# Local attention with outputs made feature by feature, and the probabilities normalised on GpSimd before their transposition

### Which function is being tuned?

```python
def local_attention(q, k, v):            # b=8, h=16, n=512, d=64, window w=32
    bq = q.reshape(b, h, nw, w, d)
    bk2, bv2 = look(bk), look(bv)        # each window sees itself and the one before
    sim = einsum('bhwie,bhwje->bhwij', bq, bk2) * 8.0
    sim = where(mask, -max, sim)
    attn = softmax(sim, -1)              # 32 queries x 64 keys
    return einsum('bhwij,bhwje->bhwie', attn, bv2).reshape(b, h, n, d)

def attn_layer(x, Wqkv, qs, ksc, Wo):
    q, k, v = split(x @ Wqkv)            # q, k: l2norm, scale per feature, rotation
    return local_attention(q, k, v).transpose(0, 2, 1, 3).reshape(b, n, 1024) @ Wo

for i in range(6):
    x = attn_layer(shift_tokens(x), ...) + x
    x = ffn_layer(shift_tokens(x), ...) + x
```

### What was edited?

The exponentials are summed by VectorE, which also takes the reciprocal, and GpSimd multiplies them by it before TensorE transposes them. The product with the values has its operands exchanged: the values are the stationary side (64 features wide) and 32 columns of transposed probabilities move, so the outputs come feature by feature in PSUM, need no transposition and are copied to `oT` at once. The column of ones goes. TensorE's transposition of the outputs and VectorE's division go. The orders of the slot are changed with it: on VectorE the normalising comes between the norms and the queries, on ScalarE the copy of the outputs comes before that of the probabilities, and in the slots of Gelu VectorE does both copies and TensorE sums the squares first.

```diff
+                def even_p(l, n):                                   # GpSimd
+                    pool.wait_ge(rden_ready, l * U + n + 1)
+                    alone(pool)
+                    pool.tensor_tensor(pe_[:, :, :], pe_[:, :, :], rden[:, :].unsqueeze(2).broadcast_to([128, HALF, 2 * WIN]),
+                                       ALU.mult).then_inc(even_ready, 1)
...
                     if s % PAIRS == 3 and span.live(s) and span.live(s + 5):
                         low_part(l, s // PAIRS + 1)
+                    if span.live(s - 3):
+                        even_p(l, s - 3)
                     if span.live(s):
                         other_part(l, s)
                         add_parts(l, s)
...
                 def copy_ot(l, n):                                  # ScalarE
-                    act.wait_ge(ot_done, l * U + n + 1)
-                    act.activation(flat(oT[:, n % 2, :, :]), t_psum[:, :], ACT.Copy).then_inc(ot_read, 1)
+                    act.wait_ge(pv_done, l * U + n + 1)
+                    act.activation(by_x(oT[:, n % 2, :, :]), ov_psum[:, :, 0:256], ACT.Copy).then_inc(ot_read, 1)
...
+                    if span.live(s - 4) and burst is None:
+                        copy_ot(l, s - 4)
...
-                    if span.live(s - 3):
+                    if span.live(s - 3) and burst is None:
                         copy_pt(l, s - 3)
                     if burst is not None:
+                        if span.live(s):
+                            for part_of in range(3):
+                                root_of(l, s, part_of)
                         act.preload_act_table_set("gelu_and_others")
...
                 def t_p(l, n, span):                                # TensorE
-                    pe.wait_ge(exp_ready, l * U + n + 1)
+                    pe.wait_ge(even_ready, l * U + n + 1)
...
                 def values(l, n, span):
...
-                    for x in range(2):
-                        r = slice(64 * x, 64 * x + 64)
-                        for jj in range(2):
-                            for par in range(2):
-                                for c in range(4):
-                                    at, v_of = (WD + 1) * (2 * jj + par), (v_sh, v_in)[c % 2]
-                                    ins = nc.tensor.matmul(ov_psum[32 * c:32 * c + 32, x, at:at + WD + 1],
-                                                           pT[r, 2 * par + jj, 32 * c:32 * c + 32],
+                    for jj in range(2):
+                        for c in range(4):
+                            at, v_of = 128 * jj + 32 * c, (v_sh, v_in)[c % 2]
+                            for x in range(2):
+                                r = slice(64 * x, 64 * x + 64)
+                                for par in range(2):
+                                    ins = nc.tensor.matmul(ov_psum[64 * par:64 * par + 64, x, at:at + 32],
                                                            v_of[r, hf, 2 * jj + c // 2, 2 * (hp % 4) + par, :],
-                                                           start=True, stop=True)
+                                                           pT[r, 2 * par + jj, 32 * c:32 * c + 32], start=True, stop=True)
                     ins.then_inc(pv_done, 1)
-
-                def t_o(l, n, span):
...
                     if span.live(s - 4):
                         values(l, s - 4, span)
+                    if not after_gelu and span.live(s - 5):
+                        out_proj(l, s - 5)
+                    if gelu and span.live(s):
+                        sum_squares(l, s, span)
                     if span.live(s - 3):
                         t_p(l, s - 3, span)
-                    if not after_gelu and span.live(s - 5):
-                        out_proj(l, s - 5)
-                    if span.live(s):
+                    if not gelu and span.live(s):
                         sum_squares(l, s, span)
-                    if span.live(s - 4):
-                        t_o(l, s - 4, span)
...
-                def outputs(l, n):                                  # VectorE
-                    o = ov_psum[:, :, 0:4 * (WD + 1)].rearrange("p x (s d) -> p x s d", d=WD + 1)
+                def normalise_p(l, n):
+                    dve.wait_ge(exp_ready, l * U + n + 1)
+                    since(dve, even_ready, l * U + n)
+                    dve.tensor_reduce(den[:, :], pe_[:, :, :], AX.X, ALU.add).then_inc(den_ready, 1)
+                    dve.wait_ge(den_ready, l * U + n + 1)
+                    dve.reciprocal(rden[:, :], den[:, :]).then_inc(rden_ready, 1)
...
                         newton(l, s - 1)
+                    if span.live(s - 3):
+                        normalise_p(l, s - 3)
+                    if span.batch(s, 8) is not None and span.live(s - 4):
+                        copy_ot(l, s - 4)
                     if span.live(s - 2):
                         normalise_qk(l, s - 2)
-                    if span.live(s - 4):
-                        outputs(l, s - 4)
+                    if span.batch(s, 8) is not None and span.live(s - 3):
+                        copy_pt(l, s - 3)
+                    if span.live(s):
+                        own_part(l, s)
```

More of the change, by code:

```diff
@@ L772, in program @@
         pT = sb(part, "pT", [128, 4, 128])
-        o_t = sb(part, "o_t", [128, 2, 4, WD])
         oT = sb(part, "oT", [128, 2, 4, 128])
-        v_in = sb(part, "v_in", [128, 2, T, HALF, WD + 1])
-        v_sh = sb(part, "v_sh", [128, 2, T, HALF, WD + 1])
+        v_in = sb(part, "v_in", [128, 2, T, HALF, WD])
+        v_sh = sb(part, "v_sh", [128, 2, T, HALF, WD])
         mx = sb(part, "mx", [128, HALF])
-        rden = sb(part, "rden", [128, 2, 4])
+        den = sb(part, "den", [128, HALF])
+        rden = sb(part, "rden", [128, HALF])
         kept = v_in[:, :, :, :, :].rearrange("p a j h d -> p (a j h d)")[:, 0:B * S].rearrange("p (b s) -> p b s", b=B)
@@ L844, in program @@
         pv_done = sem("pv_done")
+        den_ready = sem("den_ready")
         rden_ready = sem("rden_ready")
-        o_ready = sem("o_ready")
-        ot_done = sem("ot_done")
+        even_ready = sem("even_ready")
         ot_read = sem("ot_read")
@@ L924, in halves, with by_x @@
             return ap.rearrange("p (h t) -> p h t", h=2)
+        def by_x(ap):
+            return ap.rearrange("p (x jj) t -> p x (jj t)", x=2)
         def layer_of(l, b):
@@ L973, in load_out_weights @@
                 def load_out_weights(l, half):
-                    since(sp, ot_done, l * U - 3 + 4 * half)
+                    since(sp, pv_done, l * U - 2 + 4 * half)
                     alone(sp)
@@ L1013, in _ @@
                     load_chunk(0, i)
-                sp.wait_ge(part_ready, 11)
+                sp.wait_ge(part_ready, 10)
                 def slot(l, s, span):
@@ L1062, in _ @@
                 pool.memset(ln_x[:, :, 0:1], 0.0).then_inc(part_ready, 1)
-                pool.memset(v_in[:, :, :, :, WD:WD + 1], 1.0).then_inc(part_ready, 1)
                 pool.memset(v_sh[0:32, :, 0, :, :], 0.0).then_inc(part_ready, 1)
-                pool.wait_ge(part_ready, 5)
+                pool.wait_ge(part_ready, 4)
                 pool.memset(xs_hi[64:128, :, 0:1].bitcast(F32), 0.0).then_inc(part_ready, 1)
                 pool.memset(xs_lo[64:128, :, 0:1].bitcast(F32), 0.0).then_inc(part_ready, 1)
-                pool.wait_ge(part_ready, 7)
+                pool.wait_ge(part_ready, 6)
                 pool.tensor_copy(band[:, 0:64], mask_bf[:, 128:192]).then_inc(part_ready, 1)
                 pool.tensor_copy(band[:, 64:256], mask_bf[:, 128 + 256 + 64:128 + 512]).then_inc(part_ready, 1)
+                pool.wait_ge(part_ready, 8)
+                pool.memset(head_ones[0:64, 0:16], 1.0).then_inc(part_ready, 1)
                 pool.wait_ge(part_ready, 9)
-                pool.memset(head_ones[0:64, 0:16], 1.0).then_inc(part_ready, 1)
+                pool.memset(head_ones[64:128, 16:32], 1.0).then_inc(part_ready, 1)
                 pool.wait_ge(part_ready, 10)
-                pool.memset(head_ones[64:128, 16:32], 1.0).then_inc(part_ready, 1)
-                pool.wait_ge(part_ready, 11)
                 def sine_tables(l):
@@ L1212, in copy_values @@
                     act.wait_ge(v_done, l * U + g + 1)
-                    act.activation(v_in[:, hf, j, :, 0:WD], t_psum[:, :].rearrange("p (h d) -> p h d", d=WD), ACT.Copy).then_inc(v_read, 1)
+                    act.activation(v_in[:, hf, j, :, :], t_psum[:, :].rearrange("p (h d) -> p h d", d=WD), ACT.Copy).then_inc(v_read, 1)
                 def high_part(l, b):
@@ L1260, in _ @@
                 scale_rows(act, 0, [(h, f) for f in (1, 3) for h in range(2)])
-                act.wait_ge(part_ready, 11)
+                act.wait_ge(part_ready, 10)
                 for i in range(2):
@@ L1284, in slot @@
                         act.preload_act_table_set("natural_log_exp_and_others")
-                    if span.live(s):
```

(29 more changed lines are left out.)

### What did one profiled run look like?

One profiled execution on the slowest core, in us unless ns is written; L12 is line 12 of the kernel. 1 busy time (PEld: TensorE's weight loads), 2 busy tenths in 40 slices (PEclk: granted clock), 3 DMA queues, 4 the chain that ended last, 5 costly groups with the idle time before them and its releaser, 6 DMA issues.

```text
span 4025.5 us, 166527 instructions
## 1 busy us (share of the span) xinstructions
PE 3718.3 (92%) x68864; PEld 2418.3 (60%) x68864; DVE 2873.8 (71%) x4194; ACT 2837.4 (70%) x4629; POOL 2597.6 (65%) x1946
## 2 busy tenths in 40 slices
PE   6989968999999999999999999999999999999997
PEld 2444426666666666666666666666666666666664
DVE  5666536777777777777777777777777777777774
ACT  3666656777777777677777777777677777777774
POOL 3212127776787777777776867667777777777672
PEclk6999978999999999999999999999999999999998
DMA  0000016555555555555555555555555555555553
GB/s 30 2 3 3 3 49 179 159 163 154 165 160 160 162 150 161 160 156 164 156 160 152 172 156 159 155 148 168 152 168 157 155 159 165 160 160 161 149 155 97
DMA packets 371435, 548.41 MB, mean 136 GB/s; under 512 B 57696, under 2 KB 268256, under 8 KB 370272
## 3 DMA queue, kind: packets, MB, share of 16 engines
q1 hardware_dynamic: 370272, 537.37, 46.7%
q10 hardware_dynamic: 384, 0.00, 0.0%
HBM read 21.50 MB, written 4.19 MB: 6 GB/s over the span
## 4 chain that ended last, share of the span: by engine, by line
PE 45%; DVE 14%; issue 7%; DMA 6%; ACT 5%; SPq 5%; POOL 3%; DVEq 0%; POOLq 0%; ACTq 0%
PE s_psum L1396 7%; PE ov_psum L1426 5%; DVE qk_t L1588 4%; PE ow_psum L1449 4%; PE qk_psum L1488 3%; SPq L998 3%; PE t_psum L1437 3%; PE ov_psum L1375 3%; PE qk_psum L1499 3%; DMA swapped<-xn 3%; DMA v_sh<-v_in 3%; DVE z L1573 2%; PE qk_psum L1340 2%; PE qk_psum L1342 2%; PE qk_psum L1341 2%
## 5 line engine op out<-in xcount | busy, mean ns | idle before, releaser
L1117 POOL TENSOR_TENSOR swapped<-swapped,rope 128x512 f32<-128x512 f32 x768 | 1124.8, 1485 | 872.1 <-DMA swapped<-xn 861.5
L1588 DVE SCALAR_TENSOR_TENSOR qk_t<-norms,z 128x1024 f32<-128x1024 f32 x384 | 615.3, 1602 | 12.8 <-DMA norms<-rnx 9.0
L1213 ACT ACTIVATE v_in<-t_psum 128x512 f32<-128x512 f32 x384 | 228.2, 594 | 508.2 <-PE t_psum L1364 508.1
L1123 POOL TENSOR_TENSOR z<-z,swapped 128x512 f32<-128x512 f32 x384 | 581.7, 1515 | 0.0
L1595 DVE TENSOR_REDUCE mx<-s_psum 128x8 f32<-128x512 f32 x384 | 265.6, 692 | 370.0 <-PE s_psum L1396 365.3
L1125 POOL TENSOR_TENSOR z<-z,swapped 128x512 f32<-128x512 f32 x384 | 516.7, 1345 | 0.0
L1573 DVE TENSOR_TENSOR z<-qk_psum,rope 128x1024 f32<-128x1024 f32 x384 | 466.3, 1214 | 2.7 <-ACT xn L1178 2.4
L1426 PEld LDWEIGHTS ov_psum<-v_sh,pT 64*32 64x32 f32 x12288 | 324.6, 106 | 204.4 <-issue 204.0
L1178 ACT ACTIVATE xn<-qk_psum 128x1024 f32<-128x1024 f32 x384 | 391.9, 1021 | 72.6 <-PE qk_psum L1342 69.0
L1426 PE MATMUL ov_psum<-v_sh,pT 64*32 64x65 f32 x12288 | 382.6, 220 | 41.3 <-DMA v_sh<-v_in 18.4
L1183 ACT ACTIVATE ln_std<-xn 128x1024 f32<-128x1024 f32 x384 | 407.2, 1061 | 12.2
(11 more groups left out here) (157 smaller groups left out, 8060.2 us busy)
## 6 DMA issues: line engine op xcount, KB each, us to landing
swapped<-xn SPq DMA_DIRECT2D x768, 256.0 KB
norms<-rnx SPq DMA_DIRECT2D x1536, 128.0 KB
v_sh<-v_in SPq DMA_DIRECT2D x384, 195.0 KB
v_sh<-v_in SPq DMA_DIRECT2D x288, 65.0 KB
stage<-in_w_qkv SPq DMA_DIRECT2D x68, 128.0 KB
ln_x<-xres SPq DMA_DIRECT2D x48, 128.0 KB
ln_x<-xres SPq DMA_DIRECT2D x48, 127.8 KB
w_o<-in_w_o SPq DMA_DIRECT2D x12, 256.0 KB, 3.3
```

What stands on the lines that cost most here:

```text
L1117: pool.tensor_tensor(x, x, rope[:, q, 1, :], ALU.mult).then_inc(other_ready, 1)
L1123: pool.tensor_tensor(z[:, k, 0, :], z[:, k, 0, :], swapped[:, k, 0, :], ALU.add).then_inc(z_ready, 1)
L1588: dve.scalar_tensor_tensor(qk_t[:, k, :, WIN:WIN + S], rnb[:, k, :, :], RN_CLAMP, z[:, k, :, :], ALU.max, ALU.mult).then_inc(qk_ready, 1)
```

### How fast was the old version?

| | before |
|---|---|
| median of 3 runs | 4021.91 us (4016.03 to 4031.3) |
| profiled execution | 4027.31 us, span 4025.5 us |
| PE (TensorE matmul) busy | 3718.3 us, 92% |
| DVE (VectorE) busy | 2873.8 us, 71% |
| ACT (ScalarE) busy | 2837.4 us, 70% |
| POOL (GpSimd) busy | 2597.6 us, 65% |
| DMA engines, mean share from 600 us on | about 0.56 |
| granted TensorE clock, same stretch | 0.99 to 1.00 |

### Faster or slower?

The kernel now needs 23.1% more time.

| | before | after |
|---|---|---|
| median | 4026.61 us (4016.03 to 4040.82, 4 runs) | 4952.35 us (4942.03 to 4972.17, 4 runs) |
| ratio | | 1.2314 (95%: 1.2271 to 1.2358) |
| profiled execution | 4027.31 us, clock 0.970 | 4942.03 us, clock 0.874 |

The kernel became slower by 926 us. The forecast had the direction but not the size: 4425 us, with a range to 4640.

The account below looks back on a forecast made before the run. A two-slot loop through GpSimd's queue was to bound the kernel: 20.5 us, eased to 19.7, or 9.85 a slot. Over 384 slots, 1.05 us more each adds 403 us, giving 4425 us, range 4180 to 4640.

Parts of the forecast that it names:

- the saved work: Four transpositions off TensorE, 0.59 us a slot; by busy times alone about 0.6 us shorter, but the forecast expected the opposite.
- the queue: GpSimd's program order: product of pair s-3 comes behind rotation of pair s-1, which waits for the swapped halves; 14.26 us.
- the loop over two slots: Norms, SyncE, landing, rotation, product, transposition, scores, norms in series: 20.5 us for two slots, taken as 19.7, against 17.53.
- TensorE's part of the loop: On TensorE, transposition of probabilities 0.59, sums of squares 0.64, scores 1.18: 2.41 us in all.
- end of scores to start of rotation: Maximum to norms on VectorE (2.23 us), SyncE's issues and DMA landing until GpSimd starts rotating: 10.52 us.
- rotation, additions and product: GpSimd's work on the younger pair, then the new 128x512 product (1.27 us): 7.24 us.
- handing over: Passing work between engines around the two-slot loop: 0.3 us.
- easing assumed by the forecast: GpSimd's slowed operations and the landing ease at a slower pace: -0.8 us, from 20.5 to 19.7.
- the forecast's path: From scores through VectorE's maximum to norms, then SyncE's issues of the norms, before the swapped halves' transfers.
- if the product were never waited for: Transfers land early, GpSimd finishes pair s-1 in time, TensorE's 0.59 us counts: about 3850 us; chance of faster 0.12.

### Why the prediction named the right loop and missed its size

**The cause.** The changed kernel is 926 us slower (4952.35 us against 4026.61) because TensorE's transposition of the probabilities now waits for GpSimd's normalising product. With the change's operations left in, but GpSimd's made from constants and nobody waiting for it, so that the transposition needed the exponentials alone, the kernel took 4095 us (one run), 1.4% above before, with GpSimd busy 85%. So the work accounts for about 1.4 of the 23.1 points. The rest comes with the dependence: the wait, the longer loop behind it and the lower clock that the wait brings.

**Right: the saved work does not count.** The forecast took 0.59 us of transpositions off each slot of TensorE and held that a wait would swallow it. TensorE's share of the span fell from 92% to 81%, and the wait for the product shows in 206 of 249 slots.

**Right: the queue and the loop over two slots.** The forecast read from the kernel before that the product would stand behind the rotation of a pair two younger, and that norms, SyncE's issues, landing, rotation, product, transposition and scores would close a loop over two slots. In the changed kernel the reciprocal was ready at 3025.92 us and the product started at 3029.51, when GpSimd had finished the younger pair. It was not so in every slot: from 1000 to 3800 us, in 83 of 249 slots, GpSimd had nothing left to do ahead of the product and waited for the reciprocal. The Trainium skill's page Perfetto Trace Analysis, section Tensor Engine Instruction, says that ACT, DVE and GPSIMD are strict FIFO; by that rule a ready operation waits for what stands ahead of it, and the trace agrees with the 3.6 us. With the product one place earlier in that queue the kernel took 4531 us. With SyncE issuing the swap's DMAs ahead of the norms', and nothing else changed, it took 4501 us: the order of issues is worth about 450 us, so it lies on the loop.

**Wrong: TensorE's part of the loop was sized at full clock and without the feed-forward matmuls.** The forecast took 2.41 us from the transposition to the end of the scores, in a loop of 19.7 us for two slots. Two such loops follow each other in the trace of the changed kernel, each from one transposition to the next but one:

| part of the loop, us | forecast | 3007.08 to 3030.67 | 3030.67 to 3052.45 |
|---|---|---|---|
| transposition to end of scores | 2.41 | 6.85 | 4.13 |
| end of scores to start of rotation | 10.52 | 9.66 | 10.56 |
| rotation, additions and product | 7.24 | 6.96 | 6.96 |
| handing over | 0.3 | 0.12 | 0.13 |
| easing assumed by the forecast | -0.8 | | |
| sum | 19.7 | 23.6 | 21.8 |

The other parts came to 16.7 and 17.7 us, against 17.3 forecast. The first row came to 6.85 and 4.13. The first loop holds six matmuls of the feed-forward network, and both hold work at half clock (chain of waits after; start, duration):

```profile
3007.08 0.65 PE t_psum L1419 x4
3007.73 0.57 PE ov_psum L1386 x16
3008.31 4.47 PE qk_psum L1502 x6
...
3030.67 1.11 PE t_psum L1419 x4
3031.78 1.01 PE ov_psum L1386 x16
3032.79 0.54 PE s_psum L1402 x2
3033.33 1.47 PE s_psum L1407 x64
3034.80 0.72 PE t_psum L1373
...
3038.98 1.03 ACT xn L1188
...
3040.17 0.50 SPq L994
...
3040.72 4.47 DMA swapped<-xn
```

The last four lines show where the second loop left the forecast's path. From the end of the scores it ran through TensorE's projections (3034.80 to 3038.95, at half clock) and ScalarE's copy to the swap's issue, and not through the norms and SyncE's issues of them; the first loop did go through these, as forecast. That the second loop's 10.56 us are close to the forecast 10.52 is luck.

The excess over these four slots is 4.44 + 1.72 = 6.16 us, 1.5 a slot. The forecast took 9.85 us a slot where 11.24 were measured, 1.4 too little; 384 slots of 1.39 us are 534 us, about the 527 between 4425 and 4952. The whole stretch agrees: added up from the timeline from 1000 to 3800 us, the time from the start of the transposition to the end of the scores is 3.84 us in the mean of 249 slots, 1.43 above the forecast's 2.41. It is 7.11 in the 31 slots with these six matmuls, and 4.57 in 63 slots with other matmuls of the feed-forward network. In the kernel before, the chain that ended last goes through the same six matmuls one slot earlier than the one whose TensorE work the forecast added up (2066.27 to 2068.68):

```profile
2057.09 2.58 PE qk_psum L1499 x6
```

At full clock they take 2.58 us of the chain there, and 2.77 us in the kernel that issues the swap first. So of the 6.16 us, about 2.7 are this work and 3.4 the lower clock. The step that failed is TensorE's term of the sum, transposition, sums of squares and scores at 0.59 + 0.64 + 1.18 = 2.41 us: any work between two members of a loop joins it, also work that is missing from the one slot it was read from, and it is paid at the clock that the loop's own waits bring about.

**Why the clock fell.** It follows from the waits. Windows of 4 us of the kernel after; the last number but two is the granted clock (1.00 is 2.4 GHz, 0.50 is 1.2 GHz), and the number behind the comma is the busy time of TensorE:

```profile
3008.00:3012.00 4.00, 4.00 (x17) 1.69 (x10) 0.23 (x1) 1.58 (x4) 3.32 (x3) 0.58 0.19 57
...
3024.00:3028.00 4.00, 3.33 (x71) 2.00 (x70) 2.99 (x4) 3.97 (x6) 4.00 (x4) 1.00 0.52 116
3028.00:3032.00 4.00, 1.33 (x12) 0.99 (x16) 1.64 (x2) 0.21 (x2) 3.56 (x3) 0.64 0.60 215
3032.00:3036.00 4.00, 4.00 (x85) 2.83 (x78) 1.10 (x2) 1.63 (x4) 3.94 (x4) 0.50 0.01 4
...
3040.00:3044.00 4.00, 4.00 (x137) 2.86 (x138) 2.27 (x2) 3.54 (x7) 0.00 (x0) 1.00 0.74 236
```

TensorE idles for 3.34 us up to 3030.67, runs at 1.2 GHz in the stretch behind it though it is busy for all of it, and is back at 2.4 GHz from 3040 on. It had idled 2.87 us up to 3007.08, and the six matmuls fall into the window at 0.58. The mean over the run fell from 0.970 to 0.874; with the dependence removed it was 0.953. The Trainium skill's page TensorE: Matmul & The Clock Gate, section HAM oscillation — how this bites in real kernels, describes a kernel whose waits between bursts get TensorE throttled, so that each burst starts slow; this trace agrees, with GpSimd where that page has a transfer. Two matmuls of no use (1.9 us a slot) put into the wait brought the clock to 0.95 and the time to 4815 us, a ratio to before of 1.193 instead of 1.231.

**What is not settled.** With the product a slot earlier on GpSimd (4531 us), or on VectorE (4377 us), the kernel stays 12.4% and 8.4% above before. The first one's trace shows the eight operations from scores to transposition in series, from one slot to the next, and a GpSimd queue that stands waiting for VectorE's reciprocal (673.6 us between 1000 and 4000 us), but their shares were not measured apart. The forecast also held that, if the product were never waited for, TensorE's saved 0.59 us would count and the time would be about 3850 us. With the wait taken away it was 4095; where the saving went isn't shown.

### What carries over to other kernels?

Normalising behind a product leaves sum and division a pipeline stage of their own; normalising ahead of it puts sum, reciprocal and product in series with the exponentials. Before an operation goes to an engine because that engine has free time, look up what stands ahead of it in that engine's program order and what that waits for; then close the loop, add up everything between two occurrences, the matmuls of other work too, and ask whether the new wait is long enough to lower TensorE's clock. Whether work or dependence costs is told apart by doing the same work from constants with nobody waiting for it.

### What did the runs show of the hardware?

GpSimd's product of 128x512 elements takes about 1.04 us or about 2.07 (from 1000 to 3800 us: shortest 1.031, median 1.060, longest 2.096, mean 1.51, where the forecast took 1.27). In the long case it runs beside VectorE's multiplication of `norms` and `z`, both in SBUF: the two overlap by over 0.3 us in all 106 products that took over 1.8 us, and in 4 of the 125 that took under 1.2. One of the long ones (timeline after):

```profile
3017.13 1.23 DVE L1591 SCALAR_TENSOR_TENSOR qk_t<-norms,z 128x1024 f32<-128x1024 f32 x1
...
3017.18 2.07 POOL L1132 TENSOR_TENSOR pe_<-pe_,rden 128x512 f32<-128x512 f32 x1 [2.32 <-DVE rden L1608]
```

The same operation of VectorE took 2.35 us at 3026.06, where GpSimd was adding. The Trainium skill's page GPSIMD Engine Reference, section Specifications, says that GpSimd's interfaces to SBUF are shared with VectorE, with contention when a VectorE instruction has two inputs in SBUF; the trace agrees, and the size here is about 1 us for either engine.

Exchanging the operands of the product with the values (64-wide weights, 32 moving columns instead of 65) left the mean of one matmul at 220 to 222 ns, as before (220 to 221); the mean load of weights rose from 106 to 136 ns.
